# Graph network, two stages on one core: three of seven parts of nodes are turned ahead of the last two window sums

## The diff under test

Part c of the nodes now has a bank by `sums_at`: parts 0 and 1 in the two banks of `ps_h`, whose last reader is the hidden layer of the last step, the others in `ps_w` as before. In the written-out last turn TensorE turns part 0 behind the window sum of step 388, part 1 behind that of step 389, and part 2 once VectorE has read the last edge weights in `ps_w`. Then come the window sums of steps 390 and 391, the wait for the last addition, and parts 3 to 6. The early parts wait only for the addition of step 383's window. The flag takes one more check: where the first target of step 384 lies below node 3 * 14 * 128 = 5376, the other program is taken.

```diff
--- before.py
+++ after.py
@@ -40,6 +40,7 @@
 CONSTS = 14 + T
 PARTS = 7
 PJ = NJ // PARTS
+AHEAD = 3
 CHUNK = 4
 HSIZES = (64, 32)
 HBEGIN = [sum(HSIZES[:q]) for q in range(len(HSIZES) + 1)]
@@ -585,6 +586,10 @@
 
             return i * (U // SLOTS) + k // SLOTS
 
+        def sums_at(c):
+
+            return ps_h[:, c, :] if c < 2 else ps_w[:, c % 4, :]
+
         def part(c, table=0):
 
             return slice((table * NJ + c * PJ) * D, (table * NJ + (c + 1) * PJ) * D)
@@ -1414,14 +1419,13 @@
                                             oh[:, k % 2, t, :], start=True, stop=True)
                 last.then_inc(L[1]["acc"], 1)
 
-            def stack_nodes():
-                for j in range(NJ):
-                    if j % PJ == 0 and j >= 4 * PJ:
-                        eng.wait_ge(s_turned_read, PARTS + j // PJ - 3)
-                    last = nc.tensor.matmul(ps_w[:, j // PJ % 4, j % PJ * D:(j % PJ + 1) * D],
-                                            big[:, j * P:(j + 1) * P], stack[:, :], start=True, stop=True)
-                    if j % PJ == PJ - 1:
-                        last.then_inc(s_turned, 1)
+            def stack_nodes(c):
+                if c >= 4:
+                    eng.wait_ge(s_turned_read, PARTS + c - 3)
+                for j in range(PJ):
+                    last = nc.tensor.matmul(sums_at(c)[:, j * D:(j + 1) * D], big[:, (c * PJ + j) * P:(c * PJ + j + 1) * P],
+                                            stack[:, :], start=True, stop=True)
+                last.then_inc(s_turned, 1)
 
             def program(fast):
                 for name in ("key_ps", "comb_ps"):
@@ -1455,6 +1459,9 @@
                         keys(1, s, k)
                     if not isinstance(s, int) or s >= 2:
                         target_sum(s - 2, k - 2)
+                    if fast and isinstance(s, int) and s >= NSB - 2:
+                        eng.wait_ge(L[1]["added"], after(NSB - U - 1))
+                        stack_nodes(s - (NSB - 2))
 
                 def target_sum(s, k):
                     if fast:
@@ -1462,13 +1469,16 @@
                     else:
                         combine(1, s, k)
                 sweep(eng, step1, head=1)
+                if fast:
+                    eng.wait_ge(L[1]["pv"], after(NSB - 1))
+                    stack_nodes(2)
                 for d in (2, 1):
                     target_sum(NSB - d, U - d)
                 if fast:
 
                     eng.wait_ge(L[1]["added"], after(NSB - 1))
-                    eng.wait_ge(L[1]["pv"], after(NSB - 1))
-                    stack_nodes()
+                    for c in range(AHEAD, PARTS):
+                        stack_nodes(c)
             both(eng, program)
 
 
@@ -1499,10 +1509,11 @@
                 V.tensor_reduce(ext[:, 0:1], rel[:, :], AX_X, ALU.max).then_inc(s_step, 1)
                 V.tensor_reduce(ext[:, 1:2], rel[:, :], AX_X, ALU.min).then_inc(s_step, 1)
                 eng.wait_ge(s_step, 5)
+                V.tensor_scalar(ext[:, 7:8], first_i[:, NSB - U:NSB - U + 1], AHEAD * PJ * P - 0.5, None, ALU.is_lt)
                 V.tensor_scalar(ext[:, 2:3], ext[:, 0:1], WIN - 0.5, None, ALU.is_gt).then_inc(s_ext, 1)
                 V.tensor_scalar(ext[:, 3:4], ext[:, 1:2], -0.5, None, ALU.is_lt).then_inc(s_ext, 1)
                 eng.wait_ge(s_ext, 2)
-                V.tensor_tensor(ext[:, 5:6], ext[:, 2:3], ext[:, 3:4], ALU.add).then_inc(s_step, 1)
+                V.scalar_tensor_tensor(ext[:, 5:6], ext[:, 2:3], ext[:, 7:8], ext[:, 3:4], ALU.add, ALU.add).then_inc(s_step, 1)
 
             def order_checks():
 
@@ -2056,7 +2067,7 @@
                         V.reciprocal(st(3, c - 3), st(2, c - 3)).then_inc(s_recip, 1)
                     if c < PARTS and turned:
                         eng.wait_ge(s_turned, done + c + 1)
-                        add_nodes(c, rows(ps_w[:, c % 4, 0:PJ * D])).then_inc(s_turned_read, 1)
+                        add_nodes(c, rows(sums_at(c)[:, 0:PJ * D])).then_inc(s_turned_read, 1)
                     if c < PARTS and not turned:
                         eng.wait_ge(s_tab[c], 16 * T * (n + 1))
                         V.tensor_tensor(work[:, part(c)], big[:, part(c)], big[:, part(c, 1)], ALU.add)\
```

## The program it belongs to

```python
# 12500 nodes of 32 features, 200000 edges sorted by dst
def _L0(features, row, col, edge_weight):
    return segment_sum(features[col] * edge_weight[:, None], row, num_segments=12500)

def _L1(x_nodes, edge_src, edge_dst, edge_sh, edge_scalars, fc_w1, fc_w2):
    h = relu(edge_scalars @ (fc_w1 * (1.0 / np.sqrt(8)))) * SQRT2              # hidden size 256
    w = (h @ (fc_w2 * (1.0 / np.sqrt(256)))).reshape(E, 4, 8, 8)
    x = x_nodes[edge_src]
    s1, v1 = x[:, :8], x[:, 8:].reshape(E, 8, 3)
    s2, v2 = edge_sh[:, 0], edge_sh[:, 1:4]
    out_s = A_SCALAR * (einsum('eu,euw->ew', s1 * s2[:, None], w[:, 0])
                        + INV_SQRT3 * einsum('eui,ei,euw->ew', v1, v2, w[:, 1]))
    out_v = A_VECTOR * INV_SQRT3 * (einsum('eu,euw,ei->ewi', s1, w[:, 2], v2)
                                    + einsum('eui,euw->ewi', v1 * s2[:, None, None], w[:, 3]))
    edge_features = concatenate([out_s, out_v.reshape(E, 24)], axis=1)
    return segment_sum(edge_features, edge_dst, num_segments=N) * (1.0 / np.sqrt(E / N))

x = layernorm(x + _L0(x, src, dst, edge_weight))
x = layernorm(x + _L1(x, src, dst, edge_attr_4, edge_attr_8, fc_w1, fc_w2))
```

## Where the time went without the edit

| | |
|---|---|
| measured, median of 3 | 3737.91 us (3737.07 to 3740.35) |
| profiled execution, its own time | 3729.11 us |
| profiled execution, span | 3727.4 us |
| TensorE matmuls busy | 3007.4 us (81%) |
| VectorE busy | 2975.2 us (80%) |
| ScalarE busy | 2695.5 us (72%) |
| GpSimd busy | 2663.6 us (71%) |
| mean granted TensorE clock | 0.923 of full rate |

### One profiled run, no edit

How to read it: one execution, slowest core, us unless ns; L and a number is a source line. 1 busy time by engine, 2 the same in 40 slices (tenths; PEclk the granted TensorE clock), 3 DMA queues, 4 the chain that set the end, 5 groups by cost and what they waited for, 6 DMA issues and landing times. The chain is left out here.

```text
span 3727.4 us, 76107 instructions
## 1 busy us (share of the span) xinstructions
PE 3007.4 (81%) x18088; PEld 2223.5 (60%) x18148; DVE 2975.2 (80%) x7157; ACT 2695.5 (72%) x8044; POOL 2663.6 (71%) x2786
## 2 busy tenths in 40 slices
PE   6556687557789977787888888888888888888887
PEld 6435465345566643445666666666666666666666
DVE  6569998787888767776888888888888888888885
ACT  4555566455666667666888888888888888888883
POOL 0777777877777767755777777777777777777771
PEclk9999999998555589878999999999999999999996
DMA  4333344233333311113111111111111111111111
GB/s 111 70 65 81 80 104 86 56 63 63 60 68 71 63 35 25 28 27 75 29 29 26 29 29 26 29 29 26 29 29 26 29 29 26 29 28 26 29 26 22
DMA packets 308798, 168.50 MB, mean 45 GB/s; under 512 B 154256, under 2 KB 300120, under 8 KB 308584
## 3 DMA queue, kind: packets, MB, share of 16 engines
q1 hardware_dynamic: 220520, 120.87, 13.0%
q0 software_dynamic: 88064, 45.26, 9.7%
HBM read 133.33 MB, written 32.55 MB: 45 GB/s over the span
## 5 line engine op out<-in xcount | busy, mean ns | idle before, releaser
L877 POOL DMA_INDIRECT gat<-nodes,gidx x1568 | 1480.4, 944 | 523.0 <-issue 455.1
L1402 PE MATMUL ps_w<-w2s,hT 128*128 128x256 f32 x6272 | 1423.9, 380 | 3.8 <-DVE prod L2014 3.8
L1402 PEld LDWEIGHTS ps_w<-w2s,hT 128*128 128x128 f32 x6272 | 1194.2, 190 | 205.9 <-issue 4.4
L864 POOL DMA_INDIRECT gat<-msgs,sh_sb x592 | 581.9, 983 | 283.7 <-issue 177.4
L864 POOL DMA_INDIRECT red<-msgs,sh_sb x592 | 595.7, 1006 | 182.9 <-issue 176.2
L2020 DVE TENSOR_REDUCE red<-prod 128x192 f32<-128x1536 f32 x392 | 683.0, 1742 | 0.2
L1088 ACT ACTIVATE hT<-ps_h 128x512 f32<-128x512 f32 x784 | 425.6, 594 | 248.0 <-PE ps_h L1391 222.8
L1108 ACT ACTIVATE junk<-iota_sb,nrel 128x128 f32<-128x128 f32 x1568 | 496.9, 392 | 0.1
L975 ACT ACTIVATE comb<-ps_w,wgt 128x32 f32<-128x32 f32 x1184 | 240.7, 289 | 255.0 <-PE ps_w L1196 252.4
L1099 ACT ACTIVATE coef<-gat,sh_sb 128x32 f32<-128x32 f32 x1568 | 417.3, 344 | 0.0
L995 ACT ACTIVATE same<-sh_sb 128x256 f32<-128x256 f32 x888 | 379.1, 514 | 7.1 <-DVE sh_sb L1700 6.5
(11 more groups left out here) (225 smaller groups left out, 4077.6 us busy)
## 6 DMA issues: line engine op xcount, KB each, us to landing
hT<-rel_rows SPq DMA_DIRECT2D x296, 128.0 KB
hs<-es_split SPq DMA_DIRECT2D x294, 96.0 KB
gat<-nodes,gidx POOLq DMA_INDIRECT x1568, 2.4
msgs<-comb SPq DMA_DIRECT2D x296, 64.0 KB
gat<-msgs,sh_sb POOLq DMA_INDIRECT x592
red<-msgs,sh_sb POOLq DMA_INDIRECT x592
es_split<-es_b SPq DMA_DIRECT2D x147, 64.0 KB
es_sb<-es SPq DMA_DIRECT2D x49, 128.0 KB
```

What stands on the lines that cost most here:

```text
L864: nc.gpsimd.indirect_dma_start(out=pulled[q][:, t, :], out_offset=None, in_=msgs[g], in_offset=bass.IndirectOffsetOnAxis(ap=pull_i[g % 2][ ...
L877: nc.gpsimd.indirect_dma_start(out=gat[:, q, t, :], out_offset=None, in_=table, in_offset=bass.IndirectOffsetOnAxis(ap=gidx[:, q, t:t + 1] ...
L1402: last = nc.tensor.matmul(ps_w[:, at, t % 2 * HID:(t % 2 + 1) * HID], hT[:, k % 2, c, t * P:(t + 1) * P], w2s[:, c, :], start=(c == 0), st ...
```

## Forecast, written ahead of the run

TensorE's waits for VectorE's last messages and additions, then 196 turning matmuls at half clock (42.02 us), set the end. Turning ends at 3709.6 instead of 3715.35, so 3737.9 less 5.75 gives 3732.1 us, between 3726.5 and 3735.5.

## On the chip

Change in run time: -0.2%.

| | before | changed |
|---|---|---|
| measured, median of 17 | 3737.07 us | 3729.86 us |
| lowest and highest | 3730.96 to 3747.5 us | 3723.3 to 3738.46 us |
| ratio, 95% interval | | 0.998 (0.9971 to 0.9988) |
| span of the profiled execution | 3727.4 us | 3722.2 us |
| mean granted TensorE clock | 0.923 | 0.922 |

The changed kernel is faster by 7.2 us between the medians. The interval leaves 4.5 to 10.8 us, so that it is clear of zero but lies across 0.2%.

A forecast was written before the change was run, and what follows sets the result against it.

The forecast's parts named there:

- predicted mechanism: Last 52 us before the closing normalisation: turning fills TensorE's 6.8 us idle between late window sums; no work moved off TensorE.
- every part at 6.0 us: Late window sums and turning: TensorE at 1.2 GHz throughout, each of the seven turned parts taking 6.0 us.
- The clock through the turning: Turning of 42.02 us: TensorE keeping or regaining 2.4 GHz would save some 20 us at most; one chance in ten.
- The tail: Last part to span end: stays 12.0 us, as VectorE catches up on three ready parts while part four is turned.
- The extra check: One small VectorE operation joining an early check, costing well under 1 us.
- The way to end slower: Early turning beside VectorE's products, or the shifted check, costs more than it fills: three parts at 9 us give 3741 us.

## Afterwards

### Why the time fell by 7.2 us, and where the prediction stood

The prediction was 3732.1 us, that is 5.75 us less, in a range of 3726.5 to 3735.5 us; measured were 3729.86 us against 3737.07, a ratio of 0.998 (0.9971 to 0.9988).

**The main cause: turning fills the idle time between TensorE's last window sums.** Turning is the work of the 196 matmuls, in seven parts, that bring the sums back to nodes on partitions. Before, TensorE idled 6.8 us of the 9.4 us between the window sum of the fourth last step (step 388 of 0 to 391) and the start of turning, waiting for VectorE's additions and messages. After, it idles 0.90 us between that sum and the turning that remains. These 5.9 us are the bulk of the 7.3 us by which the stretch from that sum to the end of the span shrank, from 63.5 to 56.25 us. Another 1.2 us are the clock's, as told below under the step that was off. With all parts turned behind the last addition, but the check and the new banks kept, the stretch was 63.6 us and the time that of before (ratio 1.000, 0.999 to 1.0009). The predicted mechanism, TensorE's waits filled with turning and no work taken off it, holds.

**How the gain divides.** With one part ahead the stretch was 59.3 us, with two 57.5 us, both at half clock throughout; with three it would be 57.4 us at half clock. So the first part brings 4.3 us, the second 1.8 and the third 0.1, by one profile of each; the times with one and two parts ahead, 2.3 and 6.4 us below the kernel before, have intervals of some 4 us to each side and cannot check these shares. The 18 us of turning that go ahead can save no more than the 6 us that were idle and not needed for the closing additions; the rest only changes places with the last two sums. The prediction counted this rightly in sum, but did not say that the third part has almost nothing left to fill.

**The step that was off: every part at 6.0 us.** The prediction took 1.2 GHz for the whole stretch, and so 6.7 us from the sum of the fourth last step over part one to the next sum. In the kernel before the clock had fallen at about 3663.5 us, 0.4 us ahead of that sum. In the changed kernel's profiled execution it fell at 3667.4 us, in the middle of part one, and the same way took 5.51 us, 1.2 less. From there to the start of the four remaining parts the prediction had 14.9 us and the trace 14.66, and from the last part's start to the end 12.0 against 11.9. These three are the difference between 5.75 and 7.3 us. The 1.2 us are a matter of chance as far as the runs show: one profile has them, while with one and with two parts ahead, part one in the same place, the way took 6.70 us. Between the end of the last edge weights and the fall lay 3.8 us before, 5.3 after, and 3.5, 3.8 and 2.1 us with no, one and two parts ahead, and no row says why it is one or the other. Nor can the times tell how often they occur: a gain of 6.2 us and one of 7.3 both lie in the interval from 4.5 to 10.8. With 4 us of matmuls that nobody reads in the idle stretch ahead of the fourth last sum, part one took 3.68 us and the stretch to the end 54.7 us.

**The clock through the turning.** The prediction gave one chance in ten to a clock kept at or brought back to 2.4 GHz. It was neither kept nor regained. Even with the idle stretch filled by matmuls that nobody reads, TensorE went to 1.2 GHz 0.83 us before the end of part one, having been busy without a gap for the 7 us before, and it stayed there through 24.1 us of unbroken turning in the changed kernel, as through 42.02 us before. The Trainium skill, "TensorE: Matmul & The Clock Gate", Part 1, describes a half-rate default that activity of the engine releases. The fall after the edge weights agrees with it (1.00 to 0.50 in this trace); the turning does not: its busy share is 1.00 by the profile and yet the granted clock is 0.50 for 42.02 us. Here the measurement decides.

**The tail: as forecast, by a step that was loose.** VectorE began on the three parts that lay ready right behind its last addition, and still waited 0.92 us for part four and 2.86 us for the last. The prediction had it catch up during part four because it waits 2.86 us in every 6.0 us. At that rate, 3.1 us of work a part, three parts would take 9.4 us; they took 5.4, since the later steps of a part's normalising stand behind the additions of the next parts. From the last part's start to the end of the span it took 11.9 us against 12.0. Nothing of the gain was given back.

**The extra check: right, as far as it shows.** It lengthens VectorE's way through the early checks from 3.94 to 4.06 us, 0.1 us. The kernel with the check and the banks but no part ahead took the time of before, an interval from 3.4 us more to 3.7 us less, and the stretch to the end is equal within 0.1 us.

**The way to end slower did not occur.** The prediction's way to a loss was early parts at 9 us, slowed by VectorE's products beside them. With one part ahead, turned at 1.2 GHz beside these products, that part took 6.18 us; the third part of the changed kernel, during which VectorE was idle, took 6.16.

### What to carry to other kernels

When a closing pass on one engine waits for the last of a chain that goes back and forth between two engines, put the pieces that the last items can't touch into the chain's waits, in the engine's own order. Count the gain by the idle time that is there, not by the work that is moved: here the first piece of 6 us brought 4.3 of the 6.2 us (all at half clock), and the third 0.1. And where a change works on 60 us of 3700, compare a stretch that begins at a common event; the spans' start of it scattered by 6 us between profiles of kernels that were alike up to there.

### What the runs showed of the hardware

Back-to-back turning matmuls, f32 with 32 columns and a new 128x128 weight for each, keep TensorE 100% busy in the profile and yet never brought its clock back from 1.2 GHz, in 42.02 us. In the run with matmuls that nobody reads ahead of the turning, the clock fell from 2.4 to 1.2 GHz near 3674.4 us although TensorE was busy without a gap for the 7 us before: 4.05 us of matmuls of 256 columns, then a window sum, then turning.

The clock's price: a part of 28 such instructions takes 6.0 us at 1.2 GHz, 0.214 us each. In the same run the first 2.78 us of part one were at 2.4 GHz and the last 0.83 us at 1.2. These 0.83 us hold some 4 of the 28 instructions and the other 24 took 2.78 us, so that a part wholly at 2.4 GHz would take some 3.2 us (an estimate from these numbers). Were the clock held for all seven, some 19 us would be to gain (7 x 2.8, an estimate too), over twice what this change brought. Whether denser matmuls between the turning ones would hold it was not tried.
